# Rotation of the state cut into four operations and placed between the links of a root chain

### What is the reference?

```python
def attn(x):                      # x (16, 256, 128), layernormed on the way in
    psi = complex(x @ W_psi.T + b_psi); phi = complex(x @ W_phi.T + b_phi)
    U = sigmoid(x @ W_gate.T + b_gate) * psi
    H = causal_convolution(U, exp((-exp(log_gamma) + 1j*omega) * t * abs(dt)))   # FFT in the reference
    # proj(z) = (z - mean) / (sqrt(var) + 1e-6)
    return real((proj(H.real) + 1j*proj(H.imag)) * conj(phi))

def moe(x):                       # 8 experts, top 2, hidden size 512
    probs = softmax(top_k(x @ gate_w.T, 2))
    return sum(probs[e] * ((silu(x @ wg[e].T) * (x @ wu[e].T)) @ wd[e].T) for e in top2)

x = x + layernorm(attn(layernorm(x)))
x = x + layernorm(moe(layernorm(x)))
```

### What does the change do?

In the seven slots of the attention pipeline, the one rotation back over 128x2048 becomes four over 128x512, issued between the links of the root chain and of the list. The low half of the expert weights' split becomes two operations, issued after the two first links of `roots_out`. `roots_out` now writes `rs_d`, `nm_d` before it starts towards `h_inv`. The rotation `turn` stands before the product with phi instead of behind it. In the slots woven into the expert tiles only the order within `roots_out` differs.

```diff
+            def turn_back_parts(t):
+                dve.wait_ge(S.b_g, t.n + 1)
+                wait(dve, S.b_h, t.n)
+                outs = sequences(back[:]).rearrange("p (c q) l -> p c q l", c=2)
+                for c in range(2):
+                    for half_of in range(2):
+                        q = slice(half_of * 2, half_of * 2 + 2)
+                        last = vec_.tensor_tensor(outs[:, c, q, :], sequences(g[:])[:, q, :],
+                                                  turns[:, c, :].unsqueeze(1).broadcast_to([P, 2, L]), ALU.mult)
+                        if c and half_of:
+                            last.then_inc(S.b_back, 1)
+                        yield
+            def split_low_parts(share):
+                dve.wait_ge(S.split_hi, share + 1)
+                for part in range(2):
+                    cols = slice(share * GU + part * I, share * GU + (part + 1) * I)
+                    at = slice(share % 2 * GU + part * I, share % 2 * GU + (part + 1) * I)
+                    last = vec_.tensor_tensor(w_lo[:, cols], raw[:, at], w_hi[:, cols].bitcast(F32), ALU.subtract)
+                    if part:
+                        last.then_inc(S.split_lo, 1)
+                    yield
-            def roots_out(th, tr):
+            def roots_out(th, tr, gap):
                 nh, nr = slice(0, 2 * TT), slice(2 * TT, 3 * TT)
-                if th:
-                    link = chained(S.h_step, 2, th)
-                    link(vec_.tensor_tensor(t1[:, nh], var_e[:, nh], y_[:, nh], ALU.mult))
-                    link(vec_.scalar_tensor_tensor(half[:, nh], t1[:, nh], ROOT_SCALE, eps_proj[:, nh], ALU.mult, ALU.add))
-                    wait(dve, S.c_hn, th.n)
-                    vec_.reciprocal(h_inv[:], half[:, nh]).then_inc(S.c_inv, 1)
                 if tr:
                     wait(dve, S.c_rows, tr.n)
                     scale_shift(moments_d, nr, rs_d[:], nm_d[:], S.c_rs3)
+                if th:
+                    vec_.tensor_tensor(t1[:, nh], var_e[:, nh], y_[:, nh], ALU.mult).then_inc(S.h_step, 1)
+                    gap()
+                    dve.wait_ge(S.h_step, th.n * 2 + 1)
+                    vec_.scalar_tensor_tensor(half[:, nh], t1[:, nh], ROOT_SCALE, eps_proj[:, nh], ALU.mult, ALU.add)\
+                        .then_inc(S.h_step, 1)
+                    gap()
+                    dve.wait_ge(S.h_step, th.n * 2 + 2)
+                    wait(dve, S.c_hn, th.n)
+                    vec_.reciprocal(h_inv[:], half[:, nh]).then_inc(S.c_inv, 1)
@@ slot
+                back_parts = turn_back_parts(at(1)) if at(1) else iter(())
+                low_parts = split_low_parts(at(0).n) if at(1) else iter(())
                 if at(2):
-                    roots(at(2), at(2), at(3), (lambda gap: list_rows(at(4), gap)) if at(4) else nothing)
-                    roots_out(at(2), at(3))
-                if at(1):
-                    turn_back(at(1))
-                    split_low(at(0).n)
+                    def between_links(gap):
+                        def one():
+                            gap()
+                            next(back_parts, None)
+                        if at(4):
+                            list_rows(at(4), one)
+                        for _ in back_parts:
+                            gap()
+                    roots(at(2), at(2), at(3), between_links)
+                    roots_out(at(2), at(3), lambda: next(low_parts, None))
+                for parts in (back_parts, low_parts):
+                    for _ in parts:
+                        pass
                 gated(at(0))
+                turn(at(0))
                 if at(2):
                     times_phi(at(2))
-                turn(at(0))
```

More of the change, by code:

```diff
@@ L1155, in drain @@
                 if s == 3:
-                    roots_out(step(5, 2), step(4, 2))
+                    roots_out(step(5, 2), step(4, 2), no_gap)
                 if s == 4:
@@ L1175, in drain @@
                 if s == 14:
-                    roots_out(step(6, 2), step(5, 2))
+                    roots_out(step(6, 2), step(5, 2), no_gap)
                 table_part(2, 15, s)
@@ L1195, in drain @@
                 if s == 25:
-                    roots_out(step(7, 2), step(6, 2))
+                    roots_out(step(7, 2), step(6, 2), no_gap)
                 table_part(3, 26, s)
@@ L1210, in drain @@
                     roots(step(8, 2), None, step(7, 2), lambda gap: list_rows(step(6, 2), gap))
-                    roots_out(None, step(7, 2))
+                    roots_out(None, step(7, 2), no_gap)
                 table_part(4, 34, s)
```

### What does the profiler show before the change?

The page is one execution under the profiler, slowest core; times in us unless marked ns, Lnnn a source line. Parts: engine busy times, 40 slices in busy tenths (PEclk is TensorE's granted clock), DMA queues, the critical chain, the costliest instruction groups (busy, mean ns, idle before and its releaser), DMA issues.

```text
span 418.1 us, 8053 instructions
## 1 busy us (share of the span) xinstructions
PE 328.1 (78%) x1977; PEld 269.2 (64%) x1977; DVE 293.7 (70%) x1128; ACT 243.5 (58%) x666; POOL 178.1 (43%) x245
## 2 busy tenths in 40 slices
PE   0658086939494878999999999999999999994670
PEld 0236082818282666978798879788888888883230
DVE  5899999999999987678694876857333333330396
ACT  3753337575757466585865686756666666662054
POOL 0000000056575636834685477578764434434000
PEclk9999576887888699999999999999999999999595
DMA  7622020113130013111211122223421111101935
GB/s 220 220 75 76 0 78 6 69 19 110 20 109 19 32 38 97 50 44 44 62 52 51 41 66 64 53 59 90 110 78 51 40 53 52 38 28 32 353 94 151
DMA packets 30108, 30.77 MB, mean 74 GB/s; under 512 B 4352, under 2 KB 24832, under 8 KB 30064
## 3 DMA queue, kind: packets, MB, share of 16 engines
q1 hardware_dynamic: 25744, 21.33, 18.1%
q0 software_dynamic: 4320, 8.92, 6.5%
HBM read 18.23 MB, written 12.01 MB: 72 GB/s over the span
## 4 chain that ended last, share of the span: by engine, by line
PE 57%; DVE 25%; issue 7%; ACT 7%; DMA 2%; POOL 0%; SPq 0%; DVEq 0%; POOLq 0%; ACTq 0%
PE ps L1404 21%; PE ps L1421 14%; PE ps L1411 7%; PE ps L1313 3%; DVE g L836 3%; DVE rot L816 3%; PE ps L1500 3%; DVE stats L772 3%; ACT h_n L533 2%; PE ps L1337 2%; PE ps L1338 2%; PE ps L1324 2%; PE ps L1395 1%; DVE front L1229 1%; PE ps L1354 1%
## 5 line engine op out<-in xcount | busy, mean ns | idle before, releaser
L414 POOL DMA_INDIRECT lists<-rows,slot_u x64 | 81.8, 1278 | 19.6 <-issue 19.2
L445 POOL DMA_INDIRECT results<-y_out,x_in x71 | 71.3, 1004 | 12.7 <-POOL carrier L444 10.2
L1421 PE MATMUL ps<-w_down,h_T 128*128 x568 | 75.2, 275 | 0.9 <-ACT y_out L622 0.9
L1229 DVE TENSOR_TENSOR front<-ps,x_c 128x512 f32<-128x512 f32 x71 | 49.0, 690 | 33.9 <-PE ps L1404 28.5
L1421 PEld LDWEIGHTS ps<-w_down,h_T 128*128 128x128 f32 x568 | 69.0, 192 | 1.3 <-issue 1.3
L1404 PE MATMUL ps<-w_hi,pb_hi 128*128 x142 | 62.3, 439 | 5.0 <-DVE front L1229 5.0
L617 ACT ACTIVATE h_T<-ps 128x512 f32<-128x512 f32 x71 | 43.1, 607 | 31.7 <-PE ps L1411 31.6
L1223 DVE TENSOR_TENSOR pb_rows<-ps,pb_hi 128x128 fp32r<-128x128 f32 x71 | 20.5, 288 | 55.8 <-ACT pb_hi L607 55.6
L1404 PE MATMUL ps<-w_lo,pb_hi 128*128 x142 | 56.1, 395 | 0.0
L1404 PE MATMUL ps<-w_hi,pb_rows 128*128 x142 | 56.0, 394 | 0.0
L612 ACT ACTIVATE x_c<-ps 128x512 f32<-128x512 f32 x71 | 43.2, 609 | 19.5 <-PE ps L1404 19.2
(11 more groups left out here) (172 smaller groups left out, 662.6 us busy)
## 6 DMA issues: line engine op xcount, KB each, us to landing
x_in<-lists SPq DMA_DIRECT2D x71, 65.0 KB, 1.9
raw<-experts SPq DMA_DIRECT2D x8, 512.0 KB, 3.9
w_hi<-results SPq DMA_DIRECT2D x8, 512.0 KB, 7.3
w_down<-experts SPq DMA_DIRECT2D x8, 256.0 KB, 4.4
out<-xt SPq DMA_DIRECT2D x8, 256.0 KB, 2.5
results<-y_out,x_in POOLq DMA_INDIRECT x71, 2.3
lists<-rows,slot_u POOLq DMA_INDIRECT x64
lists<-raw SPq DMA_DIRECT2D x8, 65.0 KB
```

The lines of the kernel that those rows point to most:

```text
L414: nc.gpsimd.indirect_dma_start(lists, bass.IndirectOffsetOnAxis(ap=slot_u[:, t.mod, j:j + 1], axis=0), rows[:, t.mod, j // TOPK, j % TOPK, ...
L445: nc.gpsimd.indirect_dma_start(results, bass.IndirectOffsetOnAxis(ap=x_in[:, t.mod, DEST:DEST + 1].bitcast(U32), axis=0), y_out[:, t.mod % ...
L1229: vec_.tensor_tensor(hidden[:, t.mod % 2, :], ps_gu(t, 1), silu[:, t.mod % 2, :], ALU.mult).then_inc(S.m_h, 1)
L1421: last = pe.matmul(ps_y, h_T[:, t.mod % 2, c * P:(c + 1) * P], w_down_cols[:, bass.ds(col + c * D, D)], start=(c == 0), stop=(c == IC - 1))
```

### How fast was the old version?

| | |
|---|---|
| median of three runs | 418.97 us (417.96 to 419.5) |
| profiled execution | 419.92 us, span 418.1 us |
| VectorE busy | 293.7 us (70%), of that 19.66 of the 20 us from 120 to 140 us |
| TensorE busy | 328.1 us (78%), 13.19 of the 20 us from 120 to 140 us |
| TensorE busy from 200 to 300 us | 96.19 of 100 us |
| VectorE, busy tenths of 40 slices | 5899999999999987678694876857333333330396 |
| TensorE, busy tenths of 40 slices | 0658086939494878999999999999999999994670 |
| chain that ended last | TensorE 57%, VectorE 25%, issue 7%, ScalarE 7% |

### What did the forecast say?

VectorE was taken to bound the attention slots (busy 19.66 of 20 us), its gains and losses summing to nothing; the last slot's later row norm moves the TensorE-bound expert tiles: 418.97 + 1.7 = 420.7 us, range 418.6 to 422.0 us.

### What happened to the run time?

Run time stayed within half a per cent, up by 0.5%.

The changed kernel took 420.77 us (median of 16 runs, 419.0 to 423.48) where the kernel before, in its 16 runs beside it, took 418.93 us (417.96 to 419.58): slower by 1.84 us. The estimated ratio is 1.005 with a 95% interval of 1.0036 to 1.0065, which is 1.5 to 2.7 us (the two medians alone give 1.0044). The profiled execution took 421.61 us with a span of 419.8 us; that of before took 419.92 us with 418.1 us.

The account below looks back on a forecast made before the run.

Parts of the forecast that it names:

- The row norm starts about 1.75 us later: 2.4 us for the quarters, less what the links save: ScalarE's row norm waits for the rows' scale and shift, now behind the four quarters, so it starts about 1.75 us later.
- the hidden links: VectorE, slot with a list: answer time of dependent small operations, already hidden in part, estimated to save 0.16 us more.
- In the last slot there is none: Last attention slot: no slack behind the later row norm, so the expert tiles' start and the end move by about 1.7 us.
- In the middle slots there is slack for that: Middle attention slots: ScalarE's later row norm, h_norm, copy of the rows and next tile's norm find slack.
- Nothing in sum: VectorE: about 0.1 us lost with a list, 0.2 us gained in each of two without, 0.3 us lost without roots.
- around the reciprocal: VectorE, links around the reciprocal in the root outputs: 0.21 us estimated saved in a slot with a list.
- The quarters: VectorE, rotation back: four at 0.60 to 0.62 us each against 2.20 us whole, a loss of 0.2 to 0.3 us.
- the halves: VectorE, low part of the split done in two operations: costs 0.06 us.
- The turn put in front of the product covers the later h_inv: Middle attention slots: the turn ahead of the product with phi covers the later arrival of h_inv; no size given.
- Its own price: VectorE: turn directly behind the gated input, and statistics directly behind the sum, expose two completions, about 0.2 us.

### Why was the prediction right?

**The outcome and its cause.** The forecast was 420.7 us, slower by 1.7 us and most likely within half a per cent; it came out at 420.77 us against 418.93 us, slower by 1.84 us, with an interval of 1.5 to 2.7 us. That the forecast is met to 0.1 us is therefore in part luck; the direction and the rough size are not. The cause is that in the last attention slot the four quarters of the rotation back now stand ahead of the scale and shift of the rows, so that these come 1.75 us later. With the change in that slot alone the kernel took 420.94 us beside 419.0 us; with that slot alone undone it took 418.97 us beside 419.0 us. With only the quarters moved, in only that slot, it took 420.5 us beside 418.83 us, and with everything but the quarters in that slot 418.35 us beside 418.83 us.

**"The row norm starts about 1.75 us later: 2.4 us for the quarters, less what the links save."** The 1.75 us is what was measured: from the scan to `nm_d` the trace has 8.54 us where it had 6.79 us. The sum given for it does not come out, though: less the 0.16 us that the prediction estimated for the hidden links, 2.4 us leave 2.24 us. The missing term is the new order of the root outputs, which the prediction does not name at this place. It puts `nm_d` ahead of the links towards `h_inv` and takes 0.47 us off: with all of the change but the quarters in the last slot, `nm_d` came 6.32 us behind the scan and not 6.79 us; with the quarters alone it came 9.02 us behind it. With the measured terms the sum closes: 2.41 us of quarters less 0.19 us of hidden links less 0.47 us make 1.75 us.

**"In the last slot there is none"** (no slack). The path behind `nm_d` is serial: row norm, h_norm, copy of the rows and norm of tile 7 on ScalarE, then TensorE's transposes, 6.57 us behind `nm_d` before and 6.60 us after. TensorE goes on into the expert tiles, 15.33 us later in both, with one idle stretch of 1.22 us ahead of the projection in both.

**"In the middle slots there is slack for that."** There is. With the last slot alone undone, `nm_d` still comes 8.13, 8.54 and 8.54 us behind the scan in slots 3 to 5 (counted from 0), where it was 6.68, 6.80 and 6.79 us, and that kernel loses nothing that can be measured.

**"Nothing in sum" on VectorE.** The forecast was 0.1 us lost in a slot with a list, 0.2 us gained in each of the two without one, 0.3 us lost in the slot without roots. From one slot's scan to the next the trace shows 20.69 us become 20.83 us with a list, 17.80 us become 17.64 us and 20.55 us become 20.35 us without one, and 17.11 us become 17.38 us without roots; from the second slot's scan to the last 96.84 us became 97.04 us, 0.2 us lost. In a slot with a list the hidden links save 0.19 us over the part of the root chain that is woven with list and quarters, and 0.18 us around the reciprocal (0.16 and 0.21 us were forecast). The quarters cost 0.21 us, the halves 0.06 us, and 0.19 us come from operations that now stand directly behind the one whose result they read and wait for it. That adds up to 0.09 us of the 0.14 us measured.

The cost of cutting is what the Trainium skill says under "VectorE: DVE Perf Modes", section "The TRN2 errata — SBUF-src ops pay a fixed extra latency per instruction": a large tile pays the fixed part once and small tiles each pay it. It gives 691 and 2291 ns for 512 and 2048 elements of an fp32 `tensor_tensor` addition; the trace agrees for the product here, with a mean of 684 ns for a quarter and 2279 ns for the whole. From start to start, where neighbours overlap, the measured cost is smaller than those durations suggest: 4 x 0.60 against 2.20 us.

**"The turn put in front of the product covers the later h_inv."** It does, and it had to: with the turn put back behind the product the kernel took 425.52 us, the product waiting 1.45 us for ScalarE's h_norm in the last slot. Its own price was foreseen a little low, at about 0.2 us a slot: put in front in the kernel before, with nothing else changed, it makes a slot 0.24 to 0.27 us longer.

**What was not foreseen.** The changed kernel scattered more, 419.0 to 423.48 us against 417.96 to 419.58 us. In its profiled run the first expert tile began only 1.25 us later than before, because its second slot's scan happened to start 0.73 us earlier; the kernels do not differ up to that scan, and over all profiled runs it starts at 25.96 to 27.00 us. The expert tiles then took 0.59 us longer, in two strokes: 0.26 us at expert tile 11 (counted from 0), where two neighbouring tiles stand 3.20 us apart and not 2.94 us, and 0.45 us at expert tile 43, where it is 3.28 us and not 2.83 us (each between transposes of the same kind). The first stroke stands also in the profiled run with the turn put back behind the product (3.19 us), one of 0.28 us near tile 45 in that with everything but the quarters in the last slot, and neither in those with only the last slot changed or undone. What makes them, and whether they belong to the changed kernel, was not tried and stays open.

### What carries over to other kernels?

When independent work is woven between dependent links, ask not only what the links save but who waits for the last link: some 0.2 us of saved latency came with 2.4 us of foreign work ahead of a value that another engine was already waiting for. Look at the last pass of a pipeline by itself; what the steady passes hide for want of anyone waiting, the last one hands on whole to the stage behind it. Here the same edit cost 0.2 us over the slots ahead of the last, and 1.9 us in the last alone (420.94 against 419.0 us).

### What did the runs show of the hardware?

The same TensorE work, from the transposes of the last attention tile (tile 7) to the first expert tile, took 15.33 us in the profiled run of before and 14.39 us in that of the kernel with everything but the quarters in the last slot, though the edit leaves that work as it is. The difference is the granted clock: from 137 to 143 us it was 0.51 of full speed (its lower level, 1.2 GHz, for nearly all of it) in the first and 0.81 in the second. It had been 1.00 in both from 120 to 132 us; then TensorE idled 2.65 and 2.19 us ahead of the transposes of the rows (at 132.64 and 131.73 us), and the clock was 0.56 and 0.54 from 132 to 137 us. These are the two rows of the view by stretches: after the stretch come the busy times (and instructions) of TensorE, its weight loads, VectorE, ScalarE and GpSimd, then the granted clock, the DMA share and GB/s. First before, then the other.

```profile
137.00:143.00 6.00, 5.25 (x17) 4.12 (x16) 5.90 (x38) 1.89 (x4) 4.78 (x5) 0.51 0.10 33
```

```profile
137.00:143.00 6.00, 4.78 (x17) 3.35 (x16) 5.76 (x41) 1.92 (x4) 3.62 (x5) 0.81 0.13 44
```

The same product for phi, two matmuls of 256 columns, shows as 1.05 us at the low level and 0.60 us at the high one; the first row is from before, the second from the other kernel.

```profile
139.92 1.05 PE L1324 MATMUL ps<-pw,x_c 128*128 128x256 f32 x2
```

```profile
139.69 0.60 PE L1384 MATMUL ps<-pw,x_c 128*128 128x256 f32 x2
```

The rise fell at another point of this work from one profiled run to the next, and moved the start of the expert tiles by up to 1.1 us (14.24 to 15.33 us): over half of what this study had to measure, so single profiles are to be compared by distances between instructions and not by their ends. The Trainium skill, "TensorE: Matmul & The Clock Gate", section "Part 1: The HAM clock gate (the "warmup" mystery)", calls the ramp run-variable for one and the same kernel. The stretch above was profiled once for each kernel and cannot show that; over the whole execution, the granted clock of the changed kernel's sixteen runs ranges from 0.909 to 0.923, which agrees.

On VectorE, an operation over 512 elements holds up its successor 0.60 us, and 0.72 us where the successor waits for its result. In the last slot of the changed kernel the scan starts 0.72 us behind the addition it reads (122.28 to 123.00), the addition 0.60 us behind the subtraction (121.68 to 122.28). A dependence between two large operations thus costs some 0.1 us, about what one between two small ones costs, 0.20 us from link to link against 0.08 us of issue.

```profile
121.68 0.68 DVE L828 TENSOR_TENSOR rot<-rot 128x512 f32<-128x512 f32 x1
122.28 0.68 DVE L829 TENSOR_TENSOR rot<-rot 128x512 f32<-128x512 f32 x1
```
